# Two of the second quarter's four mode transfers move from SyncE's queue to ScalarE's in an eight-core Fourier-operator kernel

**Profile.** How to read it: one execution, slowest core, us unless ns; L and a number is a source line. 1 busy time by engine, 2 the same in 40 slices (tenths; PEclk the granted TensorE clock), 3 DMA queues, 4 the chain that set the end, 5 groups by cost and what they waited for, 6 DMA issues and landing times.

```text
span 453.8 us, 20280 instructions; the slowest of 8 cores (444.7 to 453.8 us)
## 1 busy us (share of the span) xinstructions
PE 415.0 (91%) x9435; PEld 299.1 (66%) x9435; DVE 250.1 (55%) x439; ACT 199.4 (44%) x296; POOL 224.3 (49%) x163
## 2 busy tenths in 40 slices
PE   7998999999999999998999999977997888999891
PEld 3674888999558889983788899545882111445461
DVE  3555586637467737474578437463540002774677
ACT  1630545751024478110345860012458887616531
POOL 3891798884819897673598975000040000240030
PEclk9998999999999999999999999998999999999997
DMA  8725000030240001204200010252000000000000
GB/s 160 193 71 168 8 5 5 10 90 3 74 132 6 4 10 31 63 4 132 78 4 4 9 34 3 51 166 105 5 4 1 2 1 1 0 0 1 1 1 23
DMA packets 10500, 18.89 MB, mean 42 GB/s; under 512 B 4488, under 2 KB 6064, under 8 KB 10288
## 3 DMA queue, kind: packets, MB, share of 16 engines
q1 hardware_dynamic: 7984, 16.22, 12.1%
q10 hardware_dynamic: 2240, 1.34, 1.3%
q0 software_dynamic: 192, 0.03, 0.2%
HBM read 10.78 MB, written 0.26 MB: 24 GB/s over the span
## 4 chain that ended last, share of the span: by engine, by line
PE 70%; DVE 14%; ACT 5%; DMA 4%; issue 4%; SPq 3%; ACTq 0%; DVEq 0%
PE ps L1084 15%; PE ps L985 9%; PE ps L1003 9%; PE ps L1069 8%; PE ps L1054 8%; PE ps L1035 5%; ACT arena L1210 4%; DMA modes<-modes 4%; PE ps L1138 4%; SPq L387 3%; PE ps L1064 3%; DVE arena L1226 3%; PE ps L901 2%; PE ps L453 2%; PE ps L952 1%
## 5 line engine op out<-in xcount | busy, mean ns | idle before, releaser
L1203 ACT ACTIVATE arena<-ps,arena 128x1024 f32<-128x1024 f32 x64 | 71.2, 1116 | 125.6 <-PE ps L1084 125.6
L318 POOL TENSOR_TENSOR modes<-arena 128x512 f32<-128x512 f32 (+1 forms) x78 | 104.0, 1373 | 41.6 <-ACT arena L1203 41.4
L1293 DVE STREAM_TRANSPOSE arena<-ps 128x512 f32<-128x512 f32 x128 | 83.7, 695 | 69.4 <-PE ps L1054 58.3
L1084 PEld LDWEIGHTS ps<-arena 64*64 64x64 f32 x4096 | 86.0, 135 | 28.5 <-issue 17.1
L1084 PE MATMUL ps<-arena 64*64 64x64 f32 x4096 | 81.3, 221 | 6.4 <-issue 4.1
L1054 PE MATMUL ps<-modes,arena 40*64 40x320 f32 x512 | 58.3, 447 | 6.2 <-DMA modes<-modes 6.2
L1226 DVE STREAM_TRANSPOSE arena<-modes 128x1024 f32<-128x1024 f32 x42 | 49.0, 1210 | 24.0 <-PE ps L985 22.3
L1069 PE MATMUL ps<-arena 64*64 64x512 f32 x384 | 58.4, 601 | 0.0
L985 PE MATMUL ps<-arena 128*64 128x80 f32 x1536 | 55.3, 233 | 1.8 <-issue 1.0
L985 PEld LDWEIGHTS ps<-arena 128*64 128x64 f32 x1536 | 54.0, 138 | 2.9 <-DVE arena L1226 1.4
L1184 ACT ACTIVATE modes<-ps 128x320 f32<-128x320 f32 x96 | 45.9, 485 | 9.2 <-PE ps L985 3.4
(11 more groups left out here) (166 smaller groups left out, 482.7 us busy)
## 6 DMA issues: line engine op xcount, KB each, us to landing
modes<-modes SPq DMA_DIRECT2D x56, 100.0 KB
arena<-sw SPq DMA_DIRECT2D x7, 640.0 KB, 5.3
arena<-tail_w SPq DMA_DIRECT2D x1, 1804.5 KB, 10.3
arena<-sw SPq DMA_DIRECT2D x4, 320.0 KB, 4.0
modes<-modes ACTq DMA_DIRECT2D x8, 100.0 KB
arena<-x SPq DMA_DIRECT2D x16, 48.0 KB
modes<-sw SPq DMA_DIRECT2D x1, 640.0 KB, 9.3
arena<-x ACTq DMA_DIRECT2D x2, 192.0 KB, 6.0
```

The lines of the kernel that those rows point to most:

```text
L318: nc.gpsimd.tensor_tensor(fold_buffer(u, q).rearrange("p (h w) -> p h w", w=32)[:, rows], src[:, 0, rows], src[:, 1, rows], ALU.subtract i ...
L1084: m = mm(bank(OUT_PAIRS[n % 3] + i)[cols, 64 * h:64 * h + 64], z_row(n // 4, a ^ i, z0)[q], back_w[q, q], start=False, stop=h == 7)
L1203: nc.scalar.activation(dst, src, ACT.Gelu, bias=cb if l else cb_raw[:, 0:1]).then_inc(x_ready, 2)
L1293: nc.vector.transpose(z_place(half, jh, jl, oh), bank(z_banks(n)[jh])).then_inc(z_sb, 1)
```

**Starting point.**

| | before |
|---|---|
| median of 3 runs | 453.42 us (452.5 to 453.87) |
| profiled execution, its time | 455.65 us |
| profiled execution, span of the slowest core | 453.8 us (all cores: 444.7 to 453.8) |
| TensorE matmul busy | 415.0 us, 91% of the span |
| VectorE, ScalarE, GpSimd busy | 250.1, 199.4, 224.3 us |
| chain that ended last | PE 70%, DVE 14%, ACT 5%, DMA 4%, issue 4%, SPq 3% |
| in that chain, `modes<-modes` transfers | 3.7% of the span; their issues on SyncE's queue (L387) 3.2% |

**Computes.**

```python
x = coords @ fc0_w + fc0_b
for sw, cw, cb in layers:                     # four of them
    x_ft = rfft2(x, norm='ortho')             # transform over w, then over h
    out = einsum('bixy,ioxy->boxy', x_ft[:, :, :20, :20], sw)   # "mixing" of channels, per mode
    out_ft = zeros(B, 32, 64, 33); out_ft[:, :, :20, :20] = out
    x1 = irfft2(out_ft, s=(64, 64))           # back over h, then over w
    x2 = einsum('bchw,oc->bohw', x, cw) + cb
    x = gelu(x1 + x2)
x = gelu(x @ fc1_w + fc1_b) @ fc2_w + fc2_b   # then one token mixer, one gated FFN, two layer norms
```

**Modification.** Behind the mixing of each layer SyncE's queue issued two transfers of quarter 0 and all four of quarters 1, 2 and 3 (14 in all), and ScalarE's queue two of quarter 0. Now SyncE's queue issues two of quarter 0, two of quarter 1 and all of quarters 2 and 3 (12), and ScalarE's queue two of quarter 0 and then two of quarter 1 (4). What is moved, the semaphores and all the waits stay as they are.

```diff
@@ block.sync @@
                 for m in range(2):
                     load_v(sp, l, 0, m)
                 for qd in range(1, QUADS):
-                    for m in range(4):
+                    for m in range(2 if qd == 1 else 4):
                         load_v(sp, l, qd, m)
@@ block.scalar @@
                 wait_copied(act, l, 15)
-                for m in range(2, 4):
-                    load_v(act, l, 0, m)
+                for qd in range(2):
+                    for m in range(2, 4):
+                        load_v(act, l, qd, m)
                 act.wait_ge(layer_w, l * 16 + 16)
```

**Outcome.** Change in run time: +0.35%.

| | before | changed |
|---|---|---|
| median of 20 runs | 453.55 us | 455.22 us |
| ratio, 95% interval | | 1.0035 (1.0020 to 1.0051) |
| mean span of the eight cores, profiled executions | 449.2 us | 450.0 us |

The change makes the kernel 0.35% slower, about 1.6 us. One run of the changed kernel (497.36 us) had four cores at a lower clock; the ratio leaves it out, the median is of all 20.

The account below looks back on a forecast made before the run. The prediction took TensorE's wait for the second quarter, through SyncE's issue queue, as the bound. A landing about 1 us sooner gives 0.29 + 0.74 + 1.0, about 2.0 us, less 0.2: about 1.8 us, 451.6 us, range 449.9 to 453.7.

Parts of the forecast that it names:

- TensorE is starved at this place: After the mixing, TensorE waits for modes moved from S to V: idle 0.29, 0.74, 1.55 us in layers 1 to 3.
- the last issue starts over 1 us sooner: On SyncE's queue, two issues fewer ahead of quarter one's last landing let its last issue start over 1 us sooner.
- the landing comes forward with the issue, by about 1 us: Second quarter's landing in V: about 1 us sooner, giving 0.29 + 0.74 + 1.0, about 2.0 us less TensorE idle time.
- what speaks for less: Transfers from S to V: if landings go by the rings' rate, not the issues, the time stays at 453.3 us.
- later quarters leave SyncE earlier, but nothing waits for them: SyncE's queue after the second quarter: later quarters also leave earlier, but nothing waits for them; no time counted.
- the first quarter pays 0.2 us for the traffic: First quarter's second half shares the rings with more traffic; 0.2 us taken off the gain.
- The way named for a slower time: Extra ScalarE transfers delay the first quarter's second half 0.5 us in four layers, second quarter gains nothing: 455.4 us; slower 0.07.

**Why the prediction was wrong.**

The forecast was 451.6 us, in a range of 449.9 to 453.7, with a chance of 0.55 for faster. Measured were 455.22 us beside 453.55, slower by 0.35%.

**The main cause.** The transfers of mixed modes (from tile S to tile V, in four quarters of four) are bound by a rate that both queues share, not by how fast a queue issues. Of quarter 1 two transfers now went over a second queue, whose packets shared this rate with SyncE's queue, where quarter 2 had moved up. In a stretch of 3 us of layer 1 the kernel before moved 151 GB/s with its one busy queue at 43.8% of the DMA engines, the changed one 148 GB/s with two queues at 23.3% and 23.1%. So quarter 1, for which TensorE stands idle, landed 0.81 us later in layer 0 (8.54 instead of 7.73, mean of the cores) and 0.45 us later in layer 1. The change in these two layers alone cost 0.26% (interval 0.08 to 0.45), in the other two 0.02% (-0.22 to 0.26); the intervals overlap, so this points to the two layers and does not prove it. That traffic on the other queue does this was shown by a kernel with quarter 1 left whole on SyncE's queue and two transfers of quarter 2 put on ScalarE's: quarter 1 landed 0.75 to 1.6 us later in every layer, and the kernel was 1.96% slower (462.58 us, four runs).

**That TensorE is starved at this place: right.** It was idle 0.29, 0.74 and 1.55 us for quarter 1 in layers 1 to 3 of one core, and 0.55, 1.25 and 1.99 in the changed kernel. A later landing moves the end of the kernel: with it 0.75 to 1.6 us later in each layer the kernel lost 1.96%.

**That the last issue starts over 1 us sooner: right.** It started 3.54 us after the layer's first issue instead of 4.99 in layer 1.

**That the landing comes forward with the issue, by about 1 us: wrong, and this is the step that failed.** The last transfer took 5.08 us from issue to landing instead of 3.33, and landed 8.62 us after the first issue instead of 8.32. The issues of 1.21 and 1.61 us on SyncE's queue were taken for the quarter's last and for what held it up. They are its first two, stayed on that queue, and took 1.21 and 1.62 us again; the two that moved had taken 0.73 and 0.59 us. With four transfers on ScalarE's queue other issues grew: 1.86 us for the third on that queue, and 1.61 and 1.46 us for the two of quarter 2 that stood next on SyncE's. Behind a hold until quarter 1 had landed, the issues of quarter 2 took 0.59 us each. What makes an issue long is not shown. The prediction did name the true limit as what speaks for less: 149 GB/s at a busy share of 0.47 with one queue, and landings that go by that rate. It gave that case no loss (the quarter lands when it did, 453.3 us), since it read the engines as not full. In the compared stretch of layer 1 this traffic got 148 to 157 GB/s in the kernel before, the changed one and the one with two transfers of quarter 2 on ScalarE's queue.

**That later quarters leave SyncE earlier, but nothing waits for them: wrong.** Nothing waits for quarter 2 at this place, but its packets took a share of the rate from quarter 1. With quarters 2 and 3 held back until quarter 1 had landed, the changed kernel landed quarter 1 0.47 and 0.26 us sooner in layers 0 and 1. The prediction put this term at nothing.

The Trainium skill, DMA: Bandwidth & Descriptors, section "Issuing engines are not separate DMA queues", says that transfers started by different engines run on the same 16 DMA engines and interleave, and that issuing from several at once only saves the sequencer's time. The traces of layers 0 to 2 agree: in layer 1 the total was 151 GB/s before and 148 after. In layer 3 two queues moved more than one (136 and 117 GB/s, means of the cores), and there quarter 1 landed no later; why the one queue fell short there is open. The same page, section "Why a DMA increments its semaphore by 16 and not by 1", says that a transfer runs on the largest number of engines, up to 16, that divides the slowest dimension of both sides; by that rule, as an estimate, 40 partitions of V from 8 partitions of S get 8 engines. The traces fit but do not prove it: 40 packets of 2,560 bytes and 8 small ones for each transfer, and a busy share of the two queues near half (44.7 and 46.4%; 50.1% with two transfers of quarter 2 on ScalarE's queue). The 16 engines as a whole could carry more: late in layer 3, with the load of the tail's weights also under way, the same core moved 191 GB/s at a share of 0.72.

**That the first quarter pays 0.2 us for the traffic: only in layer 0.** Its second half landed at 6.28 us instead of 6.04 there, and no later in layers 1 to 3 (5.74, 5.59 and 5.53 us instead of 5.77, 5.89 and 5.82).

**The way named for a slower time** put a delay of 0.5 us on the first quarter in each layer and gave 455.4 us. The time is near; the mechanism was another one. The second quarter was not only left without a gain, it came later, and in two layers, not four.

**What the loss is made of.** With quarter 2 held back until quarter 1 had landed, the split kernel landed quarter 1 at 8.07 and 8.45 us in layers 0 and 1, instead of 8.54 and 8.71: a little over half of the delay (0.47 of 0.81 us, 0.26 of 0.45) is the share that quarter 2 took. With that hold in both kernels, the split one still landed it 0.48 and 0.28 us later. Where this remainder comes from is open. The hold cost 0.24% by itself, so no kernel tried here gave the time back, and how much of the 0.35% belongs to either part is known from the landings only. Why quarter 1 lands no later in layer 2 is open as well; its landing there scatters by half a microsecond between profiles. A shorter hold, until quarter 0 had landed, gave 0.23% (0.04 to 0.42) and settled nothing.

Stretches at half clock come on top on single cores. Of the 1.35 us by which the first transform back over w started later in the changed kernel's trace, 0.84 lie in layers 0 and 1 and 0.56 in layer 3, where the landing did not move but three cores had 3.4 us at a granted clock of 0.50 (1.2 GHz) behind the longer idle time. Over the traces a stretch at half clock followed the wait of layer 3 on 11 of 32 cores where that layer was split, without or with a hold, and on 1 of 24 where its transfers stood as before. The kernel with layers 2 and 3 split had it on two cores and was no slower, so its price in the time is not shown.

**What to carry to other kernels.**

A second queue can help only where the issues are the limit, which they were not here. Before splitting a transfer over two queues, compare the GB/s and the DMA busy share of the stretch with one queue and with two queues at work; if the rate is the same in both, expect nothing from the split. Then the order of the bytes counts: what is needed first should be alone in flight, and freeing the first queue lets less urgent transfers catch up with the urgent ones on the second. Long issues on a queue are no proof that the queue is the limit: see first which transfers they belong to, and whether the change moves those.

**What the runs showed of the hardware that was not expected.**

- In layer 1 this traffic moved at 151 GB/s with one busy queue and 148 GB/s with two, at a busy share of 44.7 and 46.4% of the 16 DMA engines. In layer 3 two queues moved 136 GB/s and one 117 (means of the cores).
- Two busy queues divided the rate in near equal parts: 23.3% on SyncE's queue and 23.1% on ScalarE's in the changed kernel, 26.7 and 23.4% with quarter 2 on ScalarE's queue.
- Four issues in a row on ScalarE's queue took 0.62, 0.97, 1.86 and 0.91 us. The fifth and sixth on SyncE's queue took 1.61 and 1.46 us beside them, and 0.73 and 0.59 us where ScalarE's queue had only two (core 2, layer 1).
- Holding two later quarters back until the one in front had landed cost 0.24% in a kernel in which they were not yet needed by TensorE's first back transforms.
